# Eight graphs through four GNN layers on one core: the graph loops of all five engines written out

## What was changed

The register loops of all five engines become Python loops, so that the periods of graphs 0 to 5 stand in the instruction stream one after the other, as those of graphs 6 and 7 do already. The order of the work, the buffers and the semaphores are the same; the values of the waits and the DRAM addresses of the loads and stores become constants.

```diff
-            with sp.Fori(0, B - 3, 2) as even:
-                for parity in range(2):
-                    b = even + parity
-                    load_x_next(b + 2)
-                    load_adj_half(b + 2, 0)
-                    load_residual(b + 1, False)
-                    store_table(b + 2, parity)
-                    load_adj_half(b + 2, 1)
-                    store_out(b)
+            for b in range(B - 2):
+                load_x_next(b + 2)
+                load_adj_half(b + 2, 0)
+                load_residual(b + 1, False)
+                store_table(b + 2, b % 2)
+                load_adj_half(b + 2, 1)
+                store_out(b)
...
-            with pool.Fori(0, B - 3, 2) as even:
-                for parity in range(2):
-                    gathers(even + 2 + parity, parity, False, True)
+            for b in range(B - 2):
+                gathers(b + 2, b % 2, False, True)
...
-            with act.Fori(0, B - 2) as b:
+            for b in range(B - 2):
                 attention(b, True, True)
...
-            with pe.Fori(0, B - 3, 2) as even:
-                for parity in range(2):
-                    attention(even + parity, parity, True, True)
+            for b in range(B - 2):
+                attention(b, b % 2, True, True)
...
-            with dve.Fori(0, B - 3, 2) as even:
-                for parity in range(2):
-                    attention(even + parity, parity, True, True)
+            for b in range(B - 2):
+                attention(b, b % 2, True, True)
```

## The program it belongs to

```python
h = jnp.maximum(_layernorm(x), 0.0)
x = x + _L0_gnn_ref(h, adj, W, b)      # x: (8, 1024, 128) f32, adj: (8, 1024, 1024) int32
...                                    # L1, L2, L3 the same way, each with its own norm

def _L0_gnn_ref(A, X, W, b):           # the max over the first 25 neighbours
    vals, idx = jax.lax.top_k(jnp.where(A != 0, -jnp.arange(N), -inf), 25)
    agg = jnp.where(valid, X[idx], -inf).max(axis=2)
    ...                                # at most 25 neighbours: maximum(agg, 0)
    return relu(concatenate([X, agg], -1) @ W + b)

def _L1_gnn_ref(h, adj, W, a):         # additive attention, one head
    Wh = h @ W.T
    e = leaky_relu((Wh @ a1)[:, :, None] + (Wh @ a2)[:, None, :], 0.2)
    return softmax(where(adj > 0, e, NEG_INF)) @ Wh

def _L2_gnn_ref(feature, graph, ...):  # dot-product attention
    h = feature @ W_w.T + W_b; q = h @ Q_w.T + Q_b; k = h @ K_w.T + K_b
    e = where(graph == 0, -1e9, leaky_relu(q @ k.T / SCALE, 0.2))
    return relu(softmax(e) @ h)

def _L3_gnn_ref(h, adj_mask, W, a):    # additive attention as in L1, eight heads of 16 channels
    ...
```

## Baseline

| what | before |
|---|---|
| time, median of 3 runs | 1954.86 us |
| the profiled execution's own time | 1950.62 us |
| its span in the profile | 1948.7 us |
| TensorE matmul busy | 1364.6 us, 70% |
| VectorE busy | 1423.3 us, 73% |
| ScalarE busy | 1128.9 us, 58% |
| GpSimd busy | 1000.2 us, 51% |
| chain that ended last, by engine | TensorE 43%, VectorE 24%, ScalarE 17%, issue 10%, GpSimd 4% |
| instruction queues of the DMA (q8, q14) | 238 packets, 2.83 MB |

### Its profile

One profiled execution on the slowest core, in us unless ns is written; L12 is line 12 of the kernel. 1 busy time (PEld: TensorE's weight loads), 2 busy tenths in 40 slices (PEclk: granted clock), 3 DMA queues, 4 the chain that ended last, 5 costly groups with the idle time before them and its releaser, 6 DMA issues.

```text
span 1948.7 us, 35437 instructions
## 1 busy us (share of the span) xinstructions
PE 1364.6 (70%) x12963; PEld 1057.9 (54%) x12995; DVE 1423.3 (73%) x4142; ACT 1128.9 (58%) x1545; POOL 1000.2 (51%) x960
## 2 busy tenths in 40 slices
PE   0002677796769677796769678696769778787876
PEld 0001455575557566576557566576457566665654
DVE  6722587879678787889678787888778875884466
ACT  1100435884569635884569735784559735983686
POOL 2777747636675447636575447636575447300000
PEclk9999789897889788897889788897889889897988
DMA  4434225213251124203251124213251114100000
GB/s 160 118 83 53 47 84 84 65 20 97 53 104 37 42 83 87 62 22 82 66 105 38 42 82 70 77 24 80 67 105 39 28 42 53 26 12 2 1 1 12
DMA packets 73924, 114.65 MB, mean 59 GB/s; under 512 B 16724, under 2 KB 50647, under 8 KB 73687
## 3 DMA queue, kind: packets, MB, share of 16 engines
q0 software_dynamic: 29696, 60.88, 18.3%
q1 hardware_dynamic: 43990, 50.95, 7.9%
HBM read 103.37 MB, written 8.39 MB: 57 GB/s over the span
## 4 chain that ended last, share of the span: by engine, by line
PE 43%; DVE 24%; ACT 17%; issue 10%; POOL 4%; DMA 0%; SPq 0%; DVEq 0%; POOLq 0%; ACTq 0%; another core or an unknown queue 0%
PE ps_a L969 8%; PE ps_e L821 7%; ACT pos L604 6%; PE ps_m L932 5%; PE ps_m L957 4%; DVE best_in L1085 4%; POOL gathered L428 4%; PE ps_e L902 3%; ACT vp_sb L590 3%; PE ps_a L921 3%; DVE gathered L1188 2%; ACT h L531 2%; PE ps_a L886 2%; PE ps_a L832 2%; DVE score L1072 2%
## 5 line engine op out<-in xcount | busy, mean ns | idle before, releaser
L428 POOL DMA_INDIRECT gathered<-feature_table,idx x832 | 868.7, 1044 | 473.1 <-issue 247.3
L604 ACT ACTIVATE pos<-ps_e,big_dst 128x1024 bf16<-128x1024 f32 x552 | 564.9, 1196 | 18.1 <-DVE pos L1309 12.7
L1301 DVE TENSOR_TENSOR pos<-pos,mask_t 128x1024 bf16<-128x1024 bf16 x512 | 330.2, 688 | 23.3 <-ACT pos L604 22.6
L886 PE MATMUL ps_a<-vp_sb,pos 128*128 128x129 bf16 x3072 | 211.0, 234 | 63.5 <-DVE pos L1322 44.7
L422 POOL TENSOR_TENSOR all_out<-all_out,recip 128x1024 f32<-128x1024 f32 x8 | 15.4, 1929 | 436.1 <-DVE recip L1399 436.1
L886 PEld LDWEIGHTS ps_a<-vp_sb,pos 128*128 128x128 bf16 x3072 | 194.6, 104 | 81.5 <-DVE pos L1322 60.6
L969 PEld LDWEIGHTS ps_a<-vp_sb,pos 128*128 128x128 bf16 x4096 | 215.1, 104 | 30.9 <-DVE pos L1301 17.3
L969 PE MATMUL ps_a<-vp_sb,pos 128*128 128x102 bf16 x4096 | 230.3, 220 | 0.0
L1188 DVE TENSOR_TENSOR gathered<-gathered 128x128 f32<-128x128 f32 (+2 forms) x256 | 128.3, 522 | 59.5 <-DMA gathered<-feature_table,idx 55.1
L932 PE MATMUL ps_m<-pos 128*128 128x128 f32 x1024 | 140.2, 296 | 9.8 <-DVE xres L1363 9.8
L821 PE MATMUL ps_e<-h_t,src_bc 128*128 128x512 f32 x288 | 141.4, 614 | 0.0
(11 more groups left out here) (174 smaller groups left out, 2234.0 us busy)
## 6 DMA issues: line engine op xcount, KB each, us to landing
adj_sb<-in_adj SPq DMA_DIRECT2D x32, 1024.0 KB, 5.7
gathered<-feature_table,idx POOLq DMA_INDIRECT x832
xin<-in_x SPq DMA_DIRECT2D x8, 512.0 KB, 5.2
x<-in_x SPq DMA_DIRECT2D x8, 512.0 KB, 4.0
feature_table<-h SPq DMA_DIRECT2D x8, 512.0 KB, 6.7
out_x<-xres SPq DMA_DIRECT2D x8, 512.0 KB
over_rows<-feature_table,over_idx POOLq DMA_INDIRECT x96, 4.9
w_sb<-in_w SPq DMA_DIRECT2D x1, 128.0 KB
```

Of the source, the lines that this page charges most:

```text
L428: pool.indirect_dma_start(out=out, out_offset=None, in_=tables[parity], in_offset=bass.IndirectOffsetOnAxis(ap=index, axis=0)).then_inc(do ...
L604: act.activation(pos[:, head % 2, j, :], wide_e[head % 2 if g else 1], ACT.Relu, bias=big_dst[:, j, head:head + 1], scale=STEEP).then_inc( ...
L886: last = pe.matmul(o, pos[:, part, j, rows(t)], vp[0][:, j, 0, k, part * W:part * W + W], start=(n == 0), stop=(n == 3 * T - 1))
L1301: dve.tensor_tensor(here, here, mask_t[:, j, :], ALU.min).then_inc(pos_ready, 1)
```

## Measured

Change in run time: -0.46%.

The changed kernel took 1946.8 us (median of six runs, 1946.01 to 1949.05) against 1955.14 us for the kernel before (1953.7 to 1957.53): a ratio of 0.9954, 95% interval 0.9943 to 0.9964, or 0.46% faster (the two medians divided give 0.9957; this ratio and those below are estimated over the single executions). The profiled executions differ by less: the spans are 1948.7 and 1944.9 us, 3.8 us apart.

A forecast was written before the change was run, and what follows sets the result against it. The prediction took the latency of a chain handing over between TensorE, VectorE and ScalarE to bound each period. Removing two branches back gave 1954.9 - 7.5 = 1947.4 us, with nothing for register arithmetic or ScalarE; range 1944.0 to 1950.5 us.

The forecast's parts named there:

- the branch back of TensorE's and VectorE's loops: Behind graphs 1 and 3, the branch ending a loop turn on these engines; removing two branches gives 7.5 us.
- The register arithmetic costs nothing on the path: In front of waits: first stage 54.52 us in the loop, 54.68 written out; last stage 61.97 and 62.04 us; no gain.
- ScalarE's branches cost nothing: ScalarE branches after five graphs; the prediction counted nothing for it.
- prediction's total for a branch: Graph 3 against graph 2, 3.77 us: TensorE held 2.08 us, the rest late mask transposes and VectorE's own branch.
- The rival of the prediction: Straight code of six periods stalls on fetch once per period by 2.1 us: +5.1, 1960 us; chance of slower 0.03.

## Afterwards

### Why the prediction was right, and where a step of it was off

**The main cause: the branch back of TensorE's and VectorE's loops, at two graph boundaries.** A period is the stretch from the start of one graph's first attention layer to that of the next. The periods of graphs 1 and 3, which hold a branch, took 222.04 and 222.08 us in the kernel before and take 218.44 and 218.43 us written out: 3.60 + 3.65 = 7.25 us, against the 7.5 us that were forecast. The periods of graphs 2 and 4 gave 0.34 us of it back, so that graphs 1 to 4 together fell by 6.9 us. The whole 3.60 us lies at the boundary. In the kernel before, TensorE came from the start of the projection to the matmul that spreads the maximum to all partitions (`ps_n` from `dmax_diag`) in 8.90 us:

```profile
649.03 1.60 PE ps_a L832 x12
...
657.93 0.32 PE ps_n L845 x2
```

In the changed kernel the same work took 5.30 us, from the line below to 657.35 us:

```profile
652.05 1.58 PE L829 MATMUL ps_a<-wcat,h_t 128*128 128x130 f32 x12 [0.78 <-ACT h_t L566]
```

A second execution of the kernel before gave 8.84 us here. With these two loops written out and the three others kept the kernel took 1945.74 us, against 1946.58 us for all five written out and 1953.55 us for the kernel before on the same chip.

**It is a wait at the branch that a prefetch hint shortens, not the loop's arithmetic.** With the loops, their register arithmetic and their branches all kept, and only a prefetch hint added for the two branches, VectorE was held for 0.46 us at the branch (2.73 us in the kernel where TensorE alone was written out), TensorE went on at once instead of after 2.08 us, and the two periods fell to 219.21 and 218.97 us. The median of the hinted kernel fell by less than its periods, to 1950.35 us from 1952.6: in its profiled execution graph 6, behind the loops, ran into two slow stretches of TensorE's clock that cost 3.1 us. What lengthened its other executions above 1950 us isn't shown.

**The register arithmetic costs nothing on the path: this step held.** The forecast took it from equal stages inside and outside the loop. With the hinted loops the periods of graphs 1 to 4 took 874.09 us in sum with all the arithmetic and two branches, against 873.76 us for straight code and 880.67 us for the kernel before. Apart from the branches, the 1559 instructions that went away lay beside the path.

**ScalarE's branches cost nothing: this step held.** ScalarE branched after five graphs; with that loop and those of SyncE and GpSimd kept, no period from graph 1 on was above 218.53 us.

**How one branch comes to 3.6 us was put wrongly.** The prediction gave 2.08 us to TensorE's stall and the rest to the late mask transposes and VectorE's own branch. The transposes start late by the stall itself and not by more. Beside TensorE's stall VectorE's branch adds next to nothing: with VectorE's loop alone written out the branch periods were still 222.02 and 221.85 us. The rest is TensorE's clock. The windows of the kernel before at the boundary behind graph 1 are those ahead of the stall, in it, and behind it up to the end of the four wide matmuls that spread the source terms. The columns are length, busy time of TensorE's matmuls, its weight loads, VectorE, ScalarE and GpSimd, then granted clock, DMA share and GB/s:

```profile
649.00:651.07 2.07, 2.04 (x16) 1.86 (x16) 2.04 (x2) 0.00 (x0) 0.00 (x0) 1.00 0.04 12
651.07:653.15 2.08, 0.00 (x1) 0.00 (x1) 2.05 (x8) 0.00 (x0) 0.00 (x0) 1.00 0.01 4
653.15:657.92 4.77, 4.77 (x22) 2.82 (x22) 1.14 (x4) 2.12 (x2) 3.82 (x2) 0.64 0.03 9
```

and of the changed kernel for the same work as in the last of them, where TensorE goes straight on:

```profile
653.92:656.98 3.06, 3.04 (x23) 1.56 (x20) 2.99 (x10) 2.12 (x2) 0.00 (x0) 1.00 0.00 0
```

TensorE sat idle for 2.08 us, and the granted clock behind it was 0.64, a mean between its two levels of 2.4 GHz (1.00) and 1.2 GHz (0.50); without the idle stretch it stayed at 1.00. The same sixteen transposes and four wide matmuls took 4.77 us instead of 3.06, 1.7 us more. That the idle stretch brings the lower clock, and not the branch, fits the kernel with TensorE's loop alone written out: there TensorE has no branch, idles for 3.1 us waiting for VectorE, and the clock behind is 0.50. Stall and clock make 2.1 + 1.7 = 3.8 us on TensorE, of which 3.6 us reach the period: in the changed kernel the matmul that spreads the maximum waits for VectorE instead, by 0.4 us. So the prediction's total for a branch (3.77 us, measured 3.60 and 3.65) was near, but one of its two named parts, VectorE's branch, is worth almost nothing there, and the largest part beside the stall, 1.7 us of slower matmuls, is not in it.

**The two stalls lie side by side, so removing either alone gains nothing.** In the kernel before, VectorE's reduction of the maximum also stands behind a branch, of its own loop:

```profile
656.53 0.28 DVE L1249 TENSOR_REDUCE dmax<-ps_n 1x1 f32<-1x128 f32 x1 [2.69 <-issue]
```

With TensorE's loop alone written out the kernel took 1952.92 us, and with VectorE's alone 1954.05 us, against 1952.6 us for the kernel before on the same chip. In the first, VectorE's 2.73 us at the branch took the place of TensorE's stall on the chain: the way from the projection to the matmul that spreads the maximum shrank from 8.90 to 8.06 us, and slower matmuls at a lower clock, at the boundary and further on, took this back. In the second the way stayed at 8.82 us, as TensorE's own stall and slow clock kept that matmul back although its input was there earlier. Only with both written out was it 5.3 us, and the gain whole.

**The rival of the prediction, a fetch stall in every period of straight code (1960 us), didn't occur.** The written-out periods of graphs 1 to 5 took 218.43 to 218.47 us, in graph 2 at a DMA share of 0.29 as in the loop. Against the loop's graphs 2 and 4 that is 0.1 to 0.2 us more, and not the 2.1 us of this rival; what those tenths are isn't shown.

**The medians moved by 8.3 us, graphs 1 to 4 by 6.9: that the time came within 0.6 us of the forecast is partly luck.** The interval of the ratio, 0.9943 to 0.9964, is 7.0 to 11.1 us, and 6.9 us lies just below it. On another chip the medians of the same two kernels, 1953.55 and 1946.58 us, are 7.0 us apart. A second source of gain isn't shown. What the traces do show is how much an execution moves by itself: the period of graph 0 in the kernel before took 217.21 us in one profile and 220.98 us in another. That is why the first pair of profiles is only 3.8 us apart: the changed kernel's graph 0 was 2.4 us longer and its start 0.7 us, and 6.9 - 2.4 - 0.7 = 3.8. A second profile of the kernel before had a span of 1952.4 us, 7.5 us above that of the changed kernel.

### What to carry to other kernels

Compare the periods of a loop turn by turn in the trace: a period that holds the branch back and one that doesn't price the branch, and a written-out copy of the same stage beside the loop prices the register arithmetic. When several engines branch at the same boundary, count their stalls as parallel and look at what TensorE's clock does behind its own: removing one stall may give nothing. A longer written-out program isn't the only way: with the loops kept, the hint took 6.6 us off the four periods, against 6.9 written out, though the median of that kernel fell by 2.3 us only.

### What the runs showed of the hardware that was not expected

A stall of 2.1 us on TensorE cost nearly as much again, 1.7 us, by the clock granted behind it (0.64 against 1.00 over the next 4.8 us). The clock moves single executions too: of identical groups of 48 matmuls most took 2.27 us at a clock of 1.00. In a graph's last stage often the first took 3.05 to 3.31 us (0.70 where it was looked at), and in some executions later ones took 3.80 to 3.87 us, at 0.55 and 0.56 in the three that were looked at, though TensorE had been busy throughout the 10.3 us ahead of one of them. Two such groups in one period are 3.1 to 3.2 us, nearly the whole effect of one branch here. And a branch back held TensorE for 1.7 to 2.1 us and VectorE for 2.7 to 2.8 us, but VectorE for 0.46 us with the hint, and TensorE for nothing that its chain shows.
